# Unread identity products on TensorE in three units, and the inputs' writes moved ahead of the step sizes' reads

## The diff under test

On TensorE a helper `fill` issues products of the 128x128 identity with itself into a bank of `work`, with start and stop set, so that the real product that comes next into that bank overwrites them. Nobody reads them and they signal nothing. Six stand in unit 2 ahead of the wait for `rows_done`, five in unit 7, and five in unit 8 ahead of the wait for `xn2_done`; each group first waits until its bank is drained. On SyncE the three writes of `u` now stand ahead of the reads of step-size chunks 0 and 1.

```diff
--- before.py
+++ after.py
@@ -426,17 +426,17 @@
                     wait_sp(dt_done, a.count(1, 1))
                     for k in range(KD):
                         sp.dma_start(blocks(dt_d, k, 1), dt[:, k, 1:NTOK]).then_inc(dt_saved[k], 16)
-                    for chunk in range(2):
-
-                        wait_sp(dt_saved[chunk], a.count(16, 16))
-                        wait_sp(dA_done, b.count(UNITS, QUADS * (chunk + 1)))
-                        sp.dma_start(dt_rep[:, chunk, :], all_states(dt_d, chunk)).then_inc(dt_in[chunk], 16)
-                    wait_sp(dt_saved[2], a.count(16, 16))
                     for chunk in range(CHUNKS):
                         wait_sp(u_in[chunk], b.count(16, 16))
                     wait_sp(u_done, a.count(1, 1))
                     for k in range(KD):
                         sp.dma_start(blocks(u_d, k, 0), u[:, k, :]).then_inc(u_saved[k], 16)
+                    for chunk in range(2):
+
+                        wait_sp(dt_saved[chunk], a.count(16, 16))
+                        wait_sp(dA_done, b.count(UNITS, QUADS * (chunk + 1)))
+                        sp.dma_start(dt_rep[:, chunk, :], all_states(dt_d, chunk)).then_inc(dt_in[chunk], 16)
+                    wait_sp(dt_saved[2], a.count(16, 16))
                     for chunk in range(2):
                         wait_sp(u_saved[chunk], a.count(16, 16))
                         wait_sp(dBx_done, b.count(UNITS, QUADS * (chunk + 1)))
@@ -794,6 +794,11 @@
             def step(s):
                 f, a, c = s.batch.plus(2), s.batch.plus(1), s.batch.plus(-1)
 
+                def fill(bank, n):
+
+                    for _ in range(n):
+                        nc.tensor.matmul(bank[:, 0:P], ident[:], ident[:], start=True, stop=True)
+
                 def project(item, names, weights, x, first=0):
                     for m in names:
                         bank, full = begin(s, f"{item}{m}")
@@ -844,6 +849,7 @@
                         bank, full = begin(s, "O1")
                         to_tokens((2,), bank, yz, w_out, KD).then_inc(full, 1)
                     if j == 2 and s.ahead:
+                        fill(begin(s, "D0")[0], 6)
                         pe.wait_ge(rows_done, a.count(1, 1))
                         logits((0,))
                     if j == 3 and s.ahead:
@@ -861,7 +867,10 @@
                         last.then_inc(full, 1)
                     if j == 6 and s.ahead:
                         project("Z", (2,), w_in, xT, KD)
+                    if j == 7 and s.behind:
+                        fill(begin(s, "U1")[0], 5)
                     if j == 8 and s.behind:
+                        fill(begin(s, "U0")[0], 5)
                         pe.wait_ge(xn2_done, c.count(3, 3))
                         turn("U", xn2)
                     if j == 9 and s.behind:
```

More of the change, by code:

```diff
@@ L428, in step @@
                         sp.dma_start(blocks(dt_d, k, 1), dt[:, k, 1:NTOK]).then_inc(dt_saved[k], 16)
+                    for chunk in range(CHUNKS):
+                        wait_sp(u_in[chunk], b.count(16, 16))
+                    wait_sp(u_done, a.count(1, 1))
+                    for k in range(KD):
+                        sp.dma_start(blocks(u_d, k, 0), u[:, k, :]).then_inc(u_saved[k], 16)
                     for chunk in range(2):
@@ L434, in step @@
                     wait_sp(dt_saved[2], a.count(16, 16))
[L435 to L439, removed]
                     for chunk in range(2):
```

## The program it belongs to

```python
def scan_step(h, inp):                       # over 324 tokens, 384 channels, 16 states
    dt_t, B_t, C_t, x_t = inp
    dA = jnp.exp(dt_t[..., None] * A)
    dBx = (dt_t * x_t)[..., None] * B_t[:, None, :]
    h = dA * h + dBx
    y = jnp.einsum('bdn,bn->bd', h, C_t)
    return (h, y)

h = concat([conv_patches(x) + pos, emb[rosa(x_txt)]], axis=1)
n = layernorm(h)
xp, z = split(n @ W_in);  xp = silu(xp)
x_dbl = xp @ W_x
dt = softplus(x_dbl[..., :R] @ W_dt + b_dt)
y = (scan(dt, B, C, xp, A) + D_skip * xp) * silu(z)
h = h + layernorm_affine(n + y @ W_out)
h = h + gelu(layernorm(h) @ W0.T + b0) @ W1.T + b1
```

## The kernel as it stood

| | before |
|---|---|
| median of 3 runs | 4470.2 us (4469.96 to 4474.91) |
| profiled execution, own time | 4467.65 us |
| its span | 4465.9 us |
| mean granted TensorE clock | 0.835 |
| TensorE matmul busy | 3663.0 us, 82% |
| VectorE busy | 3843.5 us, 86% |
| ScalarE busy | 3359.9 us, 75% |
| GpSimd busy | 3744.8 us, 84% |
| idle of VectorE before its scans | 426.2 us, 396.3 of it ended by ScalarE's decays |

### One profiled run, no edit

The page is one execution under the profiler, slowest core; times in us unless marked ns, Lnnn a source line. Parts: engine busy times, 40 slices in busy tenths (PEclk is TensorE's granted clock), DMA queues, the critical chain, the costliest instruction groups (busy, mean ns, idle before and its releaser), DMA issues.

```text
span 4465.9 us, 63744 instructions
## 1 busy us (share of the span) xinstructions
PE 3663.0 (82%) x16165; PEld 2106.4 (47%) x16165; DVE 3843.5 (86%) x3768; ACT 3359.9 (75%) x6023; POOL 3744.8 (84%) x2786
## 2 busy tenths in 40 slices
PE   3688888888888888888888888888888888888876
PEld 2344544544444444444544444444545444444544
DVE  6689889889888888889889888889889888888886
ACT  1677777777777777777777787777777777777774
POOL 2788888888888888888888888888888888888884
PEclk9688888888888888888888888888888888888887
DMA  2332332332332332333332323323323323323320
GB/s 61 125 102 98 124 101 98 124 102 97 124 102 97 124 101 97 124 98 101 124 100 99 124 96 103 124 95 104 124 94 105 124 94 105 124 88 110 118 85 26
DMA packets 187983, 464.56 MB, mean 104 GB/s; under 512 B 23701, under 2 KB 97236, under 8 KB 187952
## 3 DMA queue, kind: packets, MB, share of 16 engines
q1 hardware_dynamic: 182352, 463.54, 31.5%
q0 software_dynamic: 5600, 0.67, 0.1%
HBM read 388.14 MB, written 82.18 MB: 105 GB/s over the span
## 4 chain that ended last, share of the span: by engine, by line
PE 41%; ACT 20%; DVE 18%; issue 15%; POOL 3%; DMA 3%; DVEq 0%; ACTq 0%; SPq 0%; POOLq 0%
PE work L802 18%; DVE states L995 11%; PE y_ps L789 9%; ACT states L636 9%; PE y_ps L824 3%; DVE big L1005 3%; PE work L809 2%; PE work L816 2%; PE y_ps L788 2%; POOL big L539 2%; PE work L859 2%; ACT xn L643 2%; ACT L740 2%; DVE stats L985 1%; DVE res L1028 1%
## 5 line engine op out<-in xcount | busy, mean ns | idle before, releaser
L995 DVE TENSOR_TENSOR_SCAN states<-states,big 128x972 f32<-128x972 f32 x1024 | 2235.9, 2183 | 426.2 <-ACT states L636 396.3
L539 POOL TENSOR_TENSOR big<-big,bcr 128x972 f32<-128x972 f32 x1024 | 2295.6, 2259 | 304.1 <-DMA big<-u_blocks 262.2
L636 ACT ACTIVATE states<-big,A 128x324 f32<-128x324 f32 x3072 | 1462.8, 523 | 298.3 <-DVE big L1005 296.0
L789 PE MATMUL y_ps<-big,fold 128*32 128x324 f32 x6144 | 999.6, 507 | 322.3 <-DVE big L1005 322.3
L1005 DVE TENSOR_TENSOR big<-states,bcr 128x972 f32<-128x972 f32 x1024 | 1192.7, 1165 | 80.4
L802 PE MATMUL work<-xT,w_in 96*128 96x324 f32 x1536 | 663.8, 584 | 190.9 <-ACT xz L652 189.8
L802 PEld LDWEIGHTS work<-xT,w_in 96*128 96x128 f32 x1536 | 355.1, 246 | 500.7 <-ACT xz L652 226.1
L789 PEld LDWEIGHTS y_ps<-big,fold 128*32 128x32 f32 x6144 | 190.1, 114 | 840.8 <-DVE big L1005 469.5
L802 PE MATMUL work<-x2T,w 96*128 96x324 f32 x1536 | 491.3, 464 | 0.6 <-ACT x2T L671 0.6
L802 PEld LDWEIGHTS work<-x2T,w 96*128 96x128 f32 x1536 | 290.9, 200 | 223.2 <-issue 130.4
L658 ACT ACTIVATE gT<-work,b 128x324 f32<-128x324 f32 x384 | 203.6, 530 | 252.2 <-PE work L802 245.4
(11 more groups left out here) (129 smaller groups left out, 4487.0 us busy)
## 6 DMA issues: line engine op xcount, KB each, us to landing
big<-dt_blocks SPq DMA_DIRECT2D x256, 486.0 KB, 5.3
big<-u_blocks SPq DMA_DIRECT2D x256, 486.0 KB, 4.9
bcr<-bc_rows SPq DMA_DIRECT2D x128, 648.0 KB, 5.0
img<-img_dram SPq DMA_DIRECT2D x64, 588.0 KB, 3.7
u_blocks<-u SPq DMA_DIRECT2D x192, 162.0 KB
dt_blocks<-dt SPq DMA_DIRECT2D x192, 161.5 KB
out_dram<-obuf SPq DMA_DIRECT2D x64, 147.0 KB
out_dram<-obuf SPq DMA_DIRECT2D x64, 96.0 KB
```

The costliest lines, as they stand in the source:

```text
L539: nc.gpsimd.tensor_tensor(rows3(dBx[:, r, :]), rows3(u_rep[:, chunk, :]), bcr[:, b.par, 0, q, None, :].broadcast_to([P, ROWS, NTOK]), ALU. ...
L636: last = nc.scalar.activation(states[:, buf, t], dt_rep[:, chunk, t], ACT.Exp, scale=A[:, e, q:q + 1])
L789: last = nc.tensor.matmul(y[BLOCK * i:BLOCK * i + BLOCK, :], fold[:], prod[:, j % PRODS, r * NTOK:(r + 1) * NTOK], start=False, stop=(q == ...
L995: nc.vector.tensor_tensor_scan(states[:, buf, 0:UNIT], states[:, buf, 0:UNIT], dBx[:, j % DRIVES, :], 0.0, ALU.mult, ALU.add).then_inc(sca ...
```

## Timing with the edit

Run time went down by 3.5%.

The changed kernel takes 4313.5 us (median of 4, 4308.3 to 4321.8), beside 4472.6 us for the kernel before in the same comparison: a ratio of 0.9646, 95% interval [0.9628, 0.9664], 159 us less.

The account below looks back on a forecast made before the run. VectorE sets the pace, its scans stopped by ScalarE's late decays. Waits of 0.77 and 1.90 us make 2.67 us per image, 171 us over 64; three quarters kept, about 125 us, gives 4345 us, between 4275 and 4460 us.

Parts of the forecast that it names:

- The main cause: TensorE runs at half clock behind pauses; unread products there hold the clock, so ScalarE's decays reach VectorE's scans sooner.
- The second low stretch: TensorE's later half-clock stretch in each image, units 8 to 10; VectorE waits 1.90 us for decays behind it.
- The first low stretch: TensorE's earlier half-clock stretch in each image, units 3 to 6; VectorE waits 0.77 us for decays behind it.
- The price of the first stretch: Projections take 4.39 us low, 2.45 high; VectorE's wait behind is 0.77 us, part of 2.67 us obtainable per image.
- Three quarters kept: GpSimd follows closely at an image's end, so of 171 us over 64 images about 125 us is kept.
- The moved writes: Inputs' writes leave before two large reads; most of GpSimd's 262.2 us wait should go, but nothing is counted.
- The price of the products: On TensorE, 0.25 us per 128-column product: 1.5 us for six, 1.2 us for five, mostly filling pauses.
- The fear that they would be too few: Products on TensorE fail to hold the clock, delay real ones: 0.5 us lost per image, about 4500 us; slower 0.11.

## Review

### Why the prediction was right in direction and range, and which steps missed

The forecast was 4345 us, 125 us faster, in a range of 4275 to 4460 us; the kernel became 159 us faster, 4313.5 us.

**The main cause held.** The forecast said that products which nobody reads would hold TensorE's clock through its pauses, that its projections would then end sooner and that ScalarE's decays, for which VectorE's scans waited, would come earlier. With the same products cut to 8 columns, everything else equal, the mean clock was 0.840 instead of 0.899 and the time 4440.6 instead of 4313.5 us: 126 of the 159 us hang on the columns that TensorE works through. Low clock went from 21.5 to 11.8 us per image, VectorE's wait before its scans from 426.2 to 270.0 us. The Trainium skill, page "TensorE: Matmul & The Clock Gate", section "What's actually happening", puts it so: "the default state is throttled, and activity releases the throttle." The traces agree: the granted clock was 0.50 in units 9 and 10 of an image before and 1.00 there with the products. (An image's scans are 16 units, 0 to 15; a wait of a unit is VectorE's wait before its scan.)

**The second low stretch: right in cause, short in reach.** The forecast took off the 1.90 us that the scan of unit 11 waited. In the mean of 55 images the waits of units 11, 12 and 14 together fell from 4.74 to 2.81 us, 1.93 us per image. But the parts are others: unit 11 fell by 0.96 us and unit 14 by 1.13 us, and unit 12 rose by 0.16 us. The wait for decays before units 11 and 12, 2.28 us together, went wholly; what stands there now, 0.72 and 0.76 us, is a wait for GpSimd. Unit 14's wait was not in the sum. ScalarE's chain of gelu and table loads starts once the feed-forward projections of units 9 to 11 are done, so it too starts earlier when these run at full clock: with the products of units 7 and 8 alone unit 14 waited 1.49 us instead of 2.46, with unit 2's alone 2.45 us. Part of its fall can also be time that VectorE now spends waiting for GpSimd just before.

**The first low stretch: this step missed.** The forecast took it that six products in unit 2 would hold the clock there and save all of 0.77 us, the wait of unit 6 in one image. In the changed kernel the stretch mostly remained, 7.3 us of low clock per image instead of 10.1, and the wait of unit 6 fell by 0.54 us, that of unit 8 by 0.06 us. Yet with the products of unit 2 alone in the kernel the stretch vanished wholly and 133 us were gained, 4335.2 us. So whether the same six products suffice is not settled by their number. The likeliest reading, which no run isolates, is that it depends on how the image falls against the changes of the clock: that differed between these two kernels and, in the changed one, between images. The same page and section of the Trainium skill say that one kernel shows different counts of slow matmuls from run to run, depending on the phase at its start. Here the difference shows between images of one run: low clock in units 2 to 6 lasted from 0 to 10.2 us.

**The price of the first stretch: too small.** The forecast called 0.77 us and 1.90 us all that can be had at once. But in the kernel before, VectorE waited 6.34 us per image for decays: 1.08 us before unit 6, 0.52 before unit 8, 1.68 and 0.60 before units 11 and 12, 2.46 before unit 14. With unit 2's products alone the waits of units 6 and 8 both went to zero, 1.60 us and not 0.77, and unit 11's fell by another 0.60 us, although low clock in units 7 to 10 stayed at 6.8 us per image.

**Three quarters kept: the factor was not tested, its reason was right.** The sum allowed 2.67 us per image and kept three quarters, 2.0 us; measured were 2.56 us (67.09 to 64.53 us per image). That the sum came out this near was in part luck: the two waits that it listed gave 1.50 us, and unit 14's unlisted 1.13 us stood in for the rest. The reason given for the discount, that GpSimd follows closely at the end of an image, was true: in the kernel before a drive was ready 1.62 us ahead of the scan of unit 12, in the changed one 0.10 us ahead, and VectorE's wait for GpSimd rose from 29.9 to 122.5 us. It also fits what stops further gains. With nine more products, low clock was halved again to 5.6 us per image and the mean clock rose to 0.946, but the time stayed at 4307.9 us while VectorE waited 200.4 us for GpSimd and only 51.2 us for decays. GpSimd in turn waited 248.8 us for its inputs there.

**The moved writes: right alone, wrong in company.** The forecast counted nothing for them. Alone they did nothing, ratio 0.9993 [0.9978, 1.0008]. With the products in place they are worth about 33 us (4346.5 us without the move), and 16 us with the products of units 7 and 8 only (4345.5 and 4329.3 us). Why is shown in part only. With the products of units 7 and 8 the move took VectorE's wait for GpSimd from 141.0 to 92.1 us, as it should where GpSimd has become a limit and gets its inputs earlier. With all the products that wait was higher with the move, 122.5 us beside 102.3 us; what fell was the wait for decays, from 185.9 to 146.7 us, with low clock going from 13.0 to 11.8 us per image. So a good part of the 33 us may come from another fall of the images against the clock and not from the inputs; no run separates the two. The forecast that most of GpSimd's wait for the inputs would go was wrong: it went from 262.2 to 203.7 us. The earlier writes gain some 0.5 us at GpSimd, since the reads that follow land later, 7.0 instead of 4.9 us after their issue.

**The price of the products: right.** Estimated at 1.5 us for six and 1.2 us for five, they took 1.60 and 1.38 us, in pauses. The fear that they would be too few and only delay real work did not come true; the nearest thing to it, eight columns each, was still 0.8% faster than the kernel before, with shorter waits before units 6 and 8 at the same low clock, for a reason not shown.

### What to carry to other kernels

Read the granted clock by windows of a few us, not as a mean: where it falls behind a pause, and an engine on the path waits for the matmuls that follow, unread products in the pause can pay, even though they keep TensorE busy for longer (1.60, 1.38 and 1.38 us, 4.4 us per image here) than the path gains (2.6 us). Each such stretch is worth what the waits behind it give, and these are found by following the order of the next engine to the end of the image, not only to the next wait. Before adding up, look at how far ahead the other producers of the bounding engine are: here GpSimd was 1.6 us ahead, that margin was used up by the change, and a transfer order that had meant nothing alone then went with 16 to 33 us. And take the waits from the mean of many images: the one image read for the forecast showed 0.77 us before unit 6, the mean was 1.08.

### What the runs showed of the hardware that was not expected

- The clock held or fell with the same instructions: in the changed kernel every image issues the same ones, and low clock in units 2 to 6 lasted from 0 to 10.2 us (7.3 in the mean). With unit 2's products alone, ten products fewer later in the image, it was zero there in all 55 images.
- Full-size weight loads (192 ns each) with 8 columns streamed did not hold the clock: 20.4 us of low clock per image, against 21.5 without any product.
- With three writes (162 KB each) moved ahead of two reads of step sizes (486 KB each), the reads of the inputs landed after 7.0 instead of 4.9 us and those of the step sizes after 8.4 instead of 5.3 us (medians), at the same total time. Why they land later was not shown.
- The clock fell behind short pauses. The forecast spoke of pauses of "about 2 us or more"; in the image that it read, TensorE stood idle 1.79 and 1.16 us ahead of the first low stretch, and 2.46 and 2.39 us ahead of the second:

```profile
2027.08 0.75 PE L789 MATMUL y_ps<-big,fold 128*32 128x324 f32 x6 [1.79 <-DVE big L1005]
...
2030.45 1.30 PE L789 MATMUL y_ps<-big,fold 128*32 128x324 f32 x6 [1.16 <-DVE big L1005]
...
2047.35 0.75 PE L789 MATMUL y_ps<-big,fold 128*32 128x324 f32 x6 [2.46 <-DVE big L1005]
2050.49 1.31 PE L816 MATMUL work<-ident,xn 98*96 98x98 f32 x6 [2.39 <-ACT xn L643]
```
